# Two attention layers on one core: block-diagonal keys for the second layer's scores, and the block turn ahead of the reading of scores

## The chip, the cores and the metric

One core of a Trainium2 chip runs the whole program in one launch. The metric is device time in microseconds; the kernel before has a median of 1815.4 us over three runs (1813.83 to 1820.91). The engines are TensorE (PE; its weight loads are shown as PEld), VectorE (DVE), ScalarE (ACT), GpSimd (POOL) and SyncE (SP), whose queue issues nearly all DMAs.

## The reference

Sixteen sequences of 256 tokens, model width 256, all in FP32. Three attentions follow each other, called A, B and C here, each with 16 heads, and then an MLP:

```
A: q = x Wq + bq, k = ctx Wk + bk, v = ctx Wv + bv       (heads of 64)
   x = LN(softmax(mask(q k^T / 8)) v Wo + bo + x) * gamma + beta
B: self-attention on x, heads of 16, with a mask:  x = LN1(x + attention(x, x) o_w + o_b)
C: cross-attention to ctx, heads of 16, no mask:   x = LN2(x + attention(x, ctx) co_w + co_b)
   x = LN3(x + relu(x lin1_w + lin1_b) lin2_w + lin2_b)
```

A is the first layer; B, C and the MLP are the second. All biases, scales and masks come as inputs, and none is left out.

## The kernel before, in words

**Bodies and streams.** The kernel works on several sequences at once. A *body* takes one step of each of five streams: x (first projections), a (attention A), b (B), c (C), m (MLP), each on another sequence. Four starting bodies fill this pipeline; twelve *full* bodies run all five streams; a last body with an order of its own empties it.

**Places.** Heads are handled two at a time, as *pairs*; there are eight pairs in each of A, B and C, so 24 in a full body. Each has a *place* in a fixed order: A0 to A5, B0, B1, C0, C1, B2, B3, A6, A7, C2, C3, B4 to B7, C4 to C7. Two pairs, an even and the odd one behind it, make a *quad*. `schedule` writes down the steps, `Line.advance` (line 80) those of a place: S (scores of this pair), R (reciprocals of the pair before), D (block turn of the pair two places back, only of even pairs in full bodies), L (the load of its blocks back from DRAM), T0 (PE turns the first head of an odd pair three places back), jobs (projections, layer norms, DMAs, listed by hand in `after`), W (weighing of a quad whose odd pair is four places back, in odd places), T1 (the second head's turn), X (exponentials of this pair), AV (evacuation of W). Each engine walks through the same list and takes the steps that concern it, in that order. So PE runs S, T0, jobs, T1 in an even place and S, jobs, W in an odd one.

**A pair's way.** PE writes scores of 2 heads x 2 query halves into two of three PSUM banks that rotate (`scores`, line 749). VectorE reads them (`extremes`, line 1057): it scales, adds the mask, writes them to `prob` in SBUF and keeps the row extreme; four instructions, a semaphore `masked` after each two. PE's next scores wait until the first half of the pair before is read (line 766). ScalarE takes exponentials with row sums (line 893). VectorE takes reciprocals (line 1078), GpSimd multiplies (`normalize`, line 1178), two instructions a pair. Then the probabilities have to be transposed for the weighing. An odd pair is turned by PE with an identity (line 778), and ScalarE copies it out. An even pair is turned by VectorE in 32 x 32 blocks into `blocks` (`turn_blocks`, line 1083, two instructions); SP then *spills* the blocks to DRAM with the block rows in another order (line 586, four DMAs) and later loads them back as `prob_b` (line 597). Weighing (line 801) needs both.

**Scores of the second layer.** Heads are 16 wide. Queries and keys are split into a high and a low part in F32R (FP32 rounded so that PE takes it in one pass), and four products of parts are stacked along the contraction, 64 rows a head. So `q4` and `k4` hold, for each pair, head 0 in partitions 0 to 63 and head 1 in 64 to 127. `save_keys`, `spread_keys` and their like (lines 554 to 584) send the parts through DRAM, one DMA of 1 MB for the keys of an attention. PE then uses two row tiles of 64 x 128 side by side: for each query half and each head one matmul with 64 rows and 256 key columns, each head into its own bank. Those of A are alike, in FP32, with two instructions for a product; the weighing uses column tiles (32 columns wide in B and C, 64 in A). All projections and turns use the whole array.

**Start.** VectorE sets a few constants (line 942 on) and then waits for the first projections.

Of the kernel before, what the change touches and what calls it, by code (L numbers as in the profile page):

```python
# [11 lines left out]
F32 = mybir.dt.float32  # L12
F32R = mybir.dt.float32r
# [4 lines left out]
P = 128  # L18
BATCH, TOK, D = 16, 256, 256
TT, DT = TOK // P, D // P  # L20
HEADS = 16
PAIRS, QUADS = HEADS // 2, HEADS // 4
# [4 lines left out]
HALF = 64  # L27
# [37 lines left out]
class Line:  # L65
# [4 lines left out]
    def __init__(self, steps, carried, blocked):  # L70
        self.steps = steps
        self.pairs = {g - len(carried): (p[1:], b) for g, (p, b) in enumerate(carried)}
        self.blocked = blocked
        self.places = 0

    def score(self, *pair):
        self.pairs[self.places] = pair, (pair[0], pair[1] // 2) in self.blocked
        self.steps.append(("S",) + pair)

    def advance(self, jobs):  # L80


        g, pairs, steps = self.places, self.pairs, self.steps

        def older(back, parity, by_blocks=None):
            pair, blocked = pairs.get(g - back, (None, None))
            return pair if pair and pair[1] % 2 == parity and by_blocks in (None, blocked) else None

        if g - 1 in pairs:
            steps.append(("R",) + pairs[g - 1][0])  # L90
        if older(BLOCKS, 0, True):
            steps.append(("D",) + older(BLOCKS, 0, True))
        if older(BLOCKS + 1, 0, True):
            steps.append(("L",) + older(BLOCKS + 1, 0, True))
        turn = older(LAG, 0, False) or older(LAG, 1)
        if turn:
            steps.append(("T0",) + turn)
        steps.extend(jobs)
        weigh = older(LAG + 1, 1)
        quad = weigh and (weigh[0], weigh[1] // 2, weigh[2])  # L100
        if quad:
            steps.append(("W",) + quad)
        if turn:
            steps.append(("T1",) + turn)
        if g in pairs:
            steps.append(("X",) + pairs[g][0])
        if quad:
            steps.append(("AV",) + quad)
        self.places += 1
# [230 lines left out]
def program(nc, io):  # L340
    with ExitStack() as ctx:
        def sb(name, shape, dt=F32):
            return ctx.enter_context(nc.sbuf_tensor(name, shape, dt))

        def sem(name):
            return ctx.enter_context(nc.semaphore(name))
# [35 lines left out]

        k_hl, q_hl = sb("k_hl", [P, 2, DT, TOK]), sb("q_hl", [P, 2, DT, TOK])

        k4 = {s: sb("k4_" + s, [P, PAIRS, TOK], F32R) for s in "BC"}
        q4 = {s: sb("q4_" + s, [P, PAIRS, TOK], F32R) for s in "BC"}
        h_t = sb("h_t", [P, FF // P, TOK])
        v1 = {s: sb("v1_" + s, [P, TT, D]) for s in "BC"}
# [25 lines left out]
        ident_ready = sem("ident_ready")  # L414
        dve_const = sem("dve_const")
        own_ready = sem("own_ready")
        mask_read = sem("mask_read")
        mask_b_ready = sem("mask_b_ready")
        pool_step = sem("pool_step")
# [43 lines left out]
        def count(b, per, n):  # L463
            return b * per + n
# [14 lines left out]
        def place(p):  # L479
            return 4 * (p // 4) + 2 * (p % 2) + (p // 2) % 2  # L480

        def score_bank(body, step, e):

            if body.full:
                return (ps_s + [ps_av])[(2 * body.place(step) + e) % 3]
            return ps_s[e]
# [18 lines left out]
        def _(sp):  # L505
# [48 lines left out]
            def save_keys(body, step):  # L554
                b = body.batch(step)
                sp.wait_ge(taken["ks"], count(b, 1, 1))
                if not (isinstance(b, int) and b == 0):
                    sp.wait_ge(spread_k["B"], count(b - 1, 16, 16))
                for part in range(PARTS):
                    sp.dma_start(k_parts["B"][0, :, part].rearrange("e r c t -> (r c) e t"),  # L560
                                 k_hl[:, part % 2]).then_inc(k_saved["B"], 16)

            def spread_keys(s, b, home):
                sp.wait_ge(k_saved[s], count(b, 16 * SAVES, 16 * SAVES))
                if s != home:
                    sp.wait_ge(scored["B"], count(b, HEADS, HEADS))
                elif s == "C" and not (isinstance(b, int) and b == 0):
                    sp.wait_ge(scored["C"], count(b - 1, HEADS, HEADS))
                kept = k_parts[s][0] if s == "B" else k_parts[s][bass.ds(b, 1)]
                rows = "e a r c t -> (e a r) c t" if s == "B" else "b e a r c t -> (b e a r) c t"  # L570
                sp.dma_start(k4[home][:, :, :].bitcast(F32), kept.rearrange(rows)).then_inc(spread_k[s], 16)

            def save_queries(s, b):
                parts = q_hl if s == "B" else k_hl
# [69 lines left out]
        def _(pe):  # L644
# [104 lines left out]
            def scores(body, step):  # L749
                _, s, p, _ = step  # L750
                b = body.batch(step)
                if s == "A":
                    pe.wait_ge(taken["q"], count(b, 4, p // 2 + 1))
                    pe.wait_ge(taken["k"], count(b, 4, p // 2 + 1))
                    q, k = q0[:, p % 4, :], k0_ctx[:, p, :]
                else:
                    pe.wait_ge(spread_k[s], count(b, 16, 16))
                    pe.wait_ge(spread_q[s], count(b, 16, 16))
                    home = HOME.get(step[3], s)
                    q, k = q4[home][:, place(p), :], k4[home][:, place(p), :]  # L760
                past = body.earlier(step, 1, lambda x: x[0] == "S")
                if past:
                    (_, s0, p0, _), b0 = past

                    same = body.full and (body.pairs.index(step) or body.before.full)
                    pe.wait_ge(masked[s0], count(b0, HEADS, 2 * p0 + (1 if same else 2)))
                if body.full and not body.before.full and step == body.pairs[0]:
                    _, s0, quad0, _ = weighing = [x for x in body.before.steps if x[0] == "W"][-1]
                    pe.wait_ge(ctx_out[s0], count(body.before.batch(weighing), QUADS, quad0 + 1))
                for t in range(TT):  # L770
                    for e in range(2):
                        r = slice(HALF * e, HALF * (e + 1))
                        last = nc.tensor.matmul(two(score_bank(body, step, e))[:, t, :], q[r, t * P:(t + 1) * P], k[r],  # L773
                                                start=True, stop=True)
                        if t == TT - 1:
                            last.then_inc(scored[s], 1)
# [83 lines left out]
        def _(act):  # L860
# [32 lines left out]
            def exps(body, step):  # L893
                _, s, p, _ = step
                b = body.batch(step)
                slot = body.slot(step, P_RING)
                for e in range(2):
                    act.wait_ge(masked[s], count(b, HEADS, 2 * p + e + 1))
                    for t in range(TT):
                        tile = prob[:, slot, e, t, :]  # L900
                        last = nc.scalar.activation(tile, tile, ACT.Exp, bias=ext[:, slot, e, t:t + 1],  # L901
                                                    scale=-1.0, accum_out=sums[:, slot, e, t:t + 1])
                    last.then_inc(exped[s], 1)
# [37 lines left out]
        def _(dve):  # L941
# [6 lines left out]
            for f in range(2):  # L948
                last = nc.vector.tensor_reduce(
                    own[:, f:f + 1], ident[:, :].rearrange("p (j f r) -> p f j r", f=2, r=DH1)[:, f],  # L950
                    AXIS.XY, ALU.add)
            last.then_inc(own_ready, 1)
            dve.wait_ge(w_in["cols"], 16)

            def constants_of_layer1():
# [10 lines left out]
            def held(value):  # L966
                return value if isinstance(value, int) else dve.to_reg(value)
# [90 lines left out]
            def extremes(body, step):  # L1058
                _, s, p, _ = step
                b = body.batch(step)  # L1060
                slot = body.slot(step, P_RING)
                if s == "A" and p == 0:
                    dve.wait_ge(mask_read, count(b, 1, 1))
                for e in range(2):
                    value = held(count(b, HEADS, 2 * p + e + 1))
                    dve.wait_ge(dve_const, 1)
                    dve.wait_ge(scored[s], value)
                    for t in range(TT):
                        mask = {"A": mask_a[:, t, :], "B": mask_b[:, t, :],
                                "C": zero[:, :].to_broadcast([P, TOK])}[s]  # L1070
                        last = nc.vector.tensor_tensor_reduce(  # L1071
                            out=prob[:, slot, e, t, :], in0=two(score_bank(body, step, e))[:, t, :], in1=mask,
                            scale=-SCALE[s], scalar=BIG, op0=ALU.add, op1=ALU.min,
                            accum_out=ext[:, slot, e, t:t + 1])
                    last.then_inc(masked[s], 1)
# [159 lines left out]
```

## Time and profile before

| | |
|---|---|
| runs shown | 1813.83, 1815.40, 1820.91 us; median 1815.4 |
| profiled execution | 1820.59 us; its span 1818.4 us |
| granted clock of PE, mean | 0.988 |
| busy: PE, PEld, DVE, ACT, POOL | 1714.5, 1284.8, 1270.7, 1190.7, 985.4 us |
| DMA | 324.11 MB, mean 178 GB/s |
| scores, line 773: matmuls of A, B, C | 1024, 544, 480 instructions |
| block turn, line 1093 | 288 instructions, 676 ns each |

The span runs from the first to the last instruction; the time of the execution is 2.2 us longer. Matmuls are pipelined: an instruction's shown duration is longer than the time by which it holds back the next, and differences of starts tell the pace.

### The profile page before, as it was taken

The page shows a single profiled execution, that of the slowest core. Times are in us where ns is not written, and L with a number is a line of the kernel's source. Part 1 is how long each engine was busy: PE and PEld are TensorE (multiplying, and loading weights), DVE is VectorE, ACT ScalarE, POOL GpSimd, SP SyncE. Part 2 cuts the span into 40 slices and gives each one's busy share as a digit, 9 for nine tenths or more (in the row PEclk, how much of TensorE's full clock was granted, in tenths as well). Part 3 has the DMA queues.
Part 4 walks back from the last instruction along what each step waited for, and adds up shares of the span by engine and source line. Part 5 has one row for each costly group of instructions (what it writes and reads, how often), then busy time and mean ns, then how long its engine had stood idle before and what let it go on. Part 6 is the DMA issues. An engine that isn't in the chain of part 4 may idle for free.

```text
span 1818.4 us, 36921 instructions
## 1 busy us (share of the span) xinstructions
PE 1714.5 (94%) x11328; PEld 1284.8 (71%) x11328; DVE 1270.7 (70%) x4778; ACT 1190.7 (65%) x3985; POOL 985.4 (54%) x1014
## 2 busy tenths in 40 slices
PE   8999999999999999999999999999999999998887
PEld 6777677777777777677777767777777777776556
DVE  4465766786768778676877858687786867667763
ACT  4374866667676666767666666776667677566752
POOL 2252745547465564747556464655647465455742
PEclk9999999999999999999999999999999999998899
DMA  7222226685766768576676847668575766613010
GB/s 252 89 97 100 82 79 216 181 279 158 238 192 203 251 172 277 163 249 185 204 250 175 280 134 240 207 192 264 179 253 158 242 214 175 198 65 134 30 58 12
DMA packets 215696, 324.11 MB, mean 178 GB/s; under 512 B 22992, under 2 KB 184144, under 8 KB 207056
## 3 DMA queue, kind: packets, MB, share of 16 engines
q1 hardware_dynamic: 215360, 321.73, 56.3%
q8 instruction: 95, 1.56, 0.4%
q14 instruction: 97, 0.79, 0.1%
q10 hardware_dynamic: 144, 0.03, 0.0%
HBM read 170.68 MB, written 150.99 MB: 177 GB/s over the span
## 4 chain that ended last, share of the span: by engine, by line
PE 77%; DMA 7%; DVE 6%; ACT 5%; SPq 3%; issue 2%; POOL 0%; POOLq 0%; DVEq 0%; ACTq 0%
PE ps_g L654 45%; PE ps_t L797 10%; PE ps_s L773 8%; PE ps_t L820 8%; DMA prob_b<-p_kept 4%; ACT prob L901 3%; DMA p_kept<-blocks 3%; PE ps_av L773 3%; PE ps_av L820 3%; DVE prob L1071 2%; SPq L595 1%; SPq L578 1%; PE ps_g L660 1%; DVE prob_b L1102 1%; DVE blocks L1093 1%
## 5 line engine op out<-in xcount | busy, mean ns | idle before, releaser
L1182 POOL TENSOR_TENSOR prob<-prob,recip 128x512 f32<-128x512 f32 x768 | 788.2, 1048 | 668.4 <-DVE recip L1081 668.1
L901 ACT ACTIVATE prob<-prob,ext 128x256 f32<-128x256 f32 x1536 | 757.2, 499 | 11.9 <-DVE ext L1071 11.5
L911 ACT ACTIVATE prob_t<-ps_t 128x512 f32<-128x512 f32 x384 | 226.4, 594 | 397.2 <-PE ps_t L797 396.5
L797 PE MATMUL ps_t<-ident,prob 128*128 128x128 f32 x1920 | 304.1, 283 | 7.2 <-DVE prob_b L1102 5.4
L901 ACT ACTIVATION_READ_ACCUMULATOR prob<-prob,ext 128x1 f32 x1536 | 295.6, 192 | 0.0
L797 PEld LDWEIGHTS ps_t<-ident,prob 128*128 128x128 f32 x1920 | 216.7, 142 | 93.3 <-issue 49.7
L1071 DVE CUSTOM_DVE_ANT_0 prob<-ps_s,mask_a 128x256 f32<-128x256 f32 x392 | 145.4, 421 | 84.0 <-PE ps_s L773 70.6
L1093 DVE STREAM_TRANSPOSE blocks<-prob 128x512 f32<-128x512 f32 x288 | 183.9, 676 | 3.1 <-POOL prob L1182 2.2
L1071 DVE CUSTOM_DVE_ANT_0 prob<-ps_s,zero 128x256 f32<-128x256 f32 x392 | 144.4, 418 | 47.0 <-PE ps_av L773 39.6
L1071 DVE CUSTOM_DVE_ANT_0 prob<-ps_s,mask_b 128x256 f32<-128x256 f32 x368 | 136.0, 417 | 24.3 <-PE ps_s L773 14.7
L773 PE MATMUL ps_s<-k_ctx,q 64*128 64x256 f32 x784 | 144.8, 402 | 5.5 <-DVE ext L1071 3.1
L654 PE MATMUL ps_g<-wo,k_ctx 128*128 128x256 f32 x512 | 121.0, 392 | 22.6 <-ACT k_ctx L920 21.6
L654 PE MATMUL ps_g<-x_t,wq 128*128 128x256 f32 x512 | 124.3, 386 | 5.8 <-DMA wq<-L_xattn_Wq 5.8
L1071 DVE DVE_READ_ACCUMULATOR2_ANT ext<- 128x1 f32 x1536 | 126.7, 82 | 0.0
L654 PEld LDWEIGHTS ps_g<-wo,k_ctx 128*128 128x128 f32 x512 | 97.2, 194 | 40.5 <-issue 26.1
L654 PE MATMUL ps_g<-c_t,wk 128*128 128x256 f32 x512 | 125.6, 388 | 0.0
L654 PE MATMUL ps_g<-x_t,wl 128*128 128x256 f32 x512 | 123.1, 384 | 1.2 <-ACT x_t L880 1.2
L654 PE MATMUL ps_g<-wv,c_t 128*128 128x256 f32 x512 | 121.0, 379 | 0.0
L654 PE MATMUL ps_g<-wl,h_t 128*128 128x256 f32 x512 | 116.8, 383 | 2.0 <-issue 2.0
L773 PEld LDWEIGHTS ps_s<-k_ctx,q 64*128 64x128 f32 x784 | 87.5, 186 | 32.6 <-issue 28.9
L654 PEld LDWEIGHTS ps_g<-x_t,wq 128*128 128x128 f32 x512 | 94.9, 192 | 19.4 <-issue 6.4
L654 PEld LDWEIGHTS ps_g<-wl,h_t 128*128 128x128 f32 x512 | 96.2, 192 | 14.9 <-issue 2.7
(104 smaller groups left out, 2967.7 us busy)
## 6 DMA issues: line engine op xcount, KB each, us to landing
p_kept<-blocks SPq DMA_DIRECT2D x576, 128.0 KB, 2.5
prob_b<-p_kept SPq DMA_DIRECT2D x144, 512.0 KB, 3.4
k_parts_C<-k_hl SPq DMA_DIRECT2D x64, 256.0 KB, 3.1
k_parts_B<-k_hl SPq DMA_DIRECT2D x64, 256.0 KB, 3.0
q_parts_B<-q_hl SPq DMA_DIRECT2D x64, 256.0 KB, 3.4
k_B<-k_parts_B SPq DMA_DIRECT2D x16, 1024.0 KB, 7.4
q_B<-q_parts_B SPq DMA_DIRECT2D x16, 1024.0 KB, 7.2
q_parts_C<-k_hl SPq DMA_DIRECT2D x64, 256.0 KB, 4.9
```

The source lines that it names most:

```text
L578: sp.dma_start(q_parts[s][:, part].rearrange("e r c t -> (r c) e t"), parts[:, part // 2]).then_inc(q_saved[s], 16)
L595: sp.dma_start(by_key[q], blocks[q * SLOT:(q + 1) * SLOT, :, :]).then_inc(spilled, 16)
L654: last = nc.tensor.matmul(out, lhs[i], rhs[i], start=i == 0, stop=i == n - 1)
L660: last = nc.tensor.transpose(ps[:, d, t * P:(t + 1) * P], src[:, t, d * P:(d + 1) * P], ident[:, :])
L773: last = nc.tensor.matmul(two(score_bank(body, step, e))[:, t, :], q[r, t * P:(t + 1) * P], k[r], start=True, stop=True)
L797: last = nc.tensor.transpose(two(ps_t[e])[:, kt, qt * P:(qt + 1) * P], src[:, e, qt, kt * P:(kt + 1) * P], ident[:, :])
L820: return nc.tensor.matmul(out, w, turned_pair, start=kt == 0, stop=kt == TT - 1, **tile)
L901: last = nc.scalar.activation(tile, tile, ACT.Exp, bias=ext[:, slot, e, t:t + 1], scale=-1.0, accum_out=sums[:, slot, e, t:t + 1])
L911: nc.scalar.activation(prob_t[:, e], two(ps_t[e]), ACT.Copy).then_inc(copied_second, 1)
L1071: last = nc.vector.tensor_tensor_reduce(out=prob[:, slot, e, t, :], in0=two(score_bank(body, step, e))[:, t, :], in1=mask, scale=-SCALE[s] ...
L1093: last = nc.vector.transpose(out[:, kt], src[:, kt])
L1182: nc.gpsimd.tensor_tensor(rows, rows, recip[:, slot, e].unsqueeze(2) .to_broadcast([P, TT, TOK]), ALU.mult).then_inc(normed[s], 1)
```

## The change

Three things, and what they need. **Keys.** `k4` gets a second half: head 0's keys stand in partitions 0 to 63 of the first half, head 1's in 64 to 127 of the second, and the rest is zero, written once by VectorE. Two DMAs of half the size fill it instead of one. **Scores of B and C.** With these keys one matmul without tiles, 128 rows and 512 columns, makes both heads' scores of a query half, so there are two matmuls for a pair instead of four. A bank then holds one query half of both heads, where it held both halves of a head; reading and exponentials of B and C go through the four parts in that order, and the semaphore counts query halves. Scores of A stay as they were. **VectorE's order.** D is put into the list at the beginning of a place, ahead of S; before, it came after S and R. On SP nothing stands between the two positions. The DMA scratch in SBUF is made smaller, since `k4` grew.

```diff
+    def begin(self):
+        if self.begun == self.places:
+            self.begun += 1
+            if self.older(BLOCKS, 0, True):
+                self.steps.append(("D",) + self.older(BLOCKS, 0, True))
     def score(self, *pair):
+        self.begin()
         ...
     def advance(self, jobs):
+        self.begin()
         if g - 1 in pairs:
             steps.append(("R",) + pairs[g - 1][0])
-        if older(BLOCKS, 0, True):
-            steps.append(("D",) + older(BLOCKS, 0, True))
...
-        k4 = {s: sb("k4_" + s, [P, PAIRS, TOK], F32R) for s in "BC"}
+        k4 = {s: sb("k4_" + s, [P, 2, PAIRS, TOK], F32R) for s in "BC"}
...
-                rows = "e a r c t -> (e a r) c t" if s == "B" else "b e a r c t -> (b e a r) c t"
-                sp.dma_start(k4[home][:, :, :].bitcast(F32), kept.rearrange(rows)).then_inc(spread_k[s], 16)
+                rows = "e a r c t -> e (a r) c t" if s == "B" else "b e a r c t -> e (b a r) c t"
+                for e in range(2):
+                    sp.dma_start(k4[home][HALF * e:HALF * (e + 1), e].bitcast(F32), kept.rearrange(rows)[e]
+                                 ).then_inc(spread_k[s], 16)
...
-                    pe.wait_ge(spread_k[s], count(b, 16, 16))
+                    pe.wait_ge(halves_cleared, 1)
+                    pe.wait_ge(spread_k[s], count(b, 32, 32))
...
-                    q, k = q4[home][:, place(p), :], k4[home][:, place(p), :]
+                    q, k = q4[home][:, place(p), :], k4[home][:, :, place(p), :]
...
+                if s != "A":
+                    for t in range(TT):
+                        nc.tensor.matmul(two(score_bank(body, step, t)), q[:, t * P:(t + 1) * P], k,
+                                         start=True, stop=True).then_inc(scored[s], 1)
+                    return
...
+            for s in "BC":
+                for e in range(2):
+                    last = nc.vector.memset(k4[s][HALF * e:HALF * (e + 1), 1 - e].bitcast(F32), 0.0)
+            last.then_inc(halves_cleared, 1)
...
-                for e in range(2):
-                    value = held(count(b, HEADS, 2 * p + e + 1))
+                for i in range(2):
+                    value = held(count(b, HEADS, 2 * p + i + 1))
                     ...
-                    for t in range(TT):
+                    for j in range(2):
+                        e, t = (i, j) if s == "A" else (j, i)
                         ...
-                            out=prob[:, slot, e, t, :], in0=two(score_bank(body, step, e))[:, t, :], in1=mask,
+                            out=prob[:, slot, e, t, :], in0=two(score_bank(body, step, i))[:, j, :], in1=mask,
...
-    nc = bacc.Bacc("TRN2", target_bir_lowering=False, num_devices=1)
+    nc = bacc.Bacc("TRN2", target_bir_lowering=False, num_devices=1, dynamic_dma_scratch_size=1024)
```

## Rows read from the trace of the kernel before

**Rows 1.** Page, part 1, row of PE: busy us (share of the span) xinstructions.

```profile
PE 1714.5 (94%) x11328; PEld 1284.8 (71%) x11328; DVE 1270.7 (70%) x4778; ACT 1190.7 (65%) x3985; POOL 985.4 (54%) x1014
```

**Rows 2.** Waits, whole span: who waited for whom, us, times, longest.

```profile
DVE prob L1071 <- PE ps_s L773: 178.5, 144, 4.5
...
PE ps_g L654 <- ACT k_ctx L920: 21.6, 13, 1.7
PE ps_s L773 <- DVE ext L1071: 20.0, 23, 2.3
...
PE ps_t L820 <- DMA prob_b<-p_kept: 13.7, 12, 2.5
```

**Rows 3.** Timeline of PE, C4 and C5: start us, us, engine line op, count.

```profile
676.21 0.38 PE L820 MATMUL ps_t<-prob_t,v_C 128*32 128x256 f32 x1
676.52 0.38 PE L773 MATMUL ps_s<-k_C,q_C 64*128 64x256 f32 x1
676.74 0.28 PE L773 MATMUL ps_s<-k_C,q_C 64*128 64x256 f32 x1
676.95 0.65 PE L797 MATMUL ps_t<-ident,prob 128*128 128x128 f32 x4
677.44 1.89 PE L654 MATMUL ps_g<-c_t,wk 128*128 128x256 f32 x8
...
679.17 0.60 PE L797 MATMUL ps_t<-ident,prob 128*128 128x128 f32 x4
680.14 1.13 PE L654 MATMUL ps_g<-x_t,wq 128*128 128x256 f32 x4
```

**Rows 4.** Timeline of four engines, places C4 to C7.

```profile
680.58 0.52 ACT L901 ACTIVATE prob<-prob,ext 128x256 f32<-128x256 f32 x1
...
682.68 0.18 DVE L1081 RECIPROCAL recip<-sums 128x4 f32<-128x4 f32 x1 [0.85 <-ACT prob L901]
...
682.94 2.04 POOL L1182 TENSOR_TENSOR prob<-prob,recip 128x512 f32<-128x512 f32 x2 [1.53 <-DVE recip L1081]
...
683.71 0.42 DVE L1071 CUSTOM_DVE_ANT_0 prob<-ps_av,zero 128x256 f32<-128x256 f32 x1 [0.27 <-PE ps_s L773]
...
685.18 1.27 DVE L1093 STREAM_TRANSPOSE blocks<-prob 128x512 f32<-128x512 f32 x2
686.38 0.65 DVE L983 TENSOR_TENSOR q<-ps_g,columns 128x512 f32<-128x512 f32 x1
...
686.25 0.38 PE L773 MATMUL ps_s<-k_C,q_C 64*128 64x256 f32 x1
```

**Rows 5.** Timeline of VectorE and PE: reading of A7, then scores of C2.

```profile
753.19 0.42 DVE L1071 CUSTOM_DVE_ANT_0 prob<-ps_av,mask_a 128x256 f32<-128x256 f32 x1 [2.79 <-PE ps_s L773]
...
754.11 0.35 PE L773 MATMUL ps_s<-k_C,q_C 64*128 64x256 f32 x1
```

**Rows 6.** Timeline of GpSimd and PE: places A7 and C2.

```profile
754.87 4.04 POOL L1182 TENSOR_TENSOR prob<-prob,recip 128x512 f32<-128x512 f32 x4 [0.90 <-DVE recip L1081]
...
758.50 0.60 PE L797 MATMUL ps_t<-ident,prob 128*128 128x128 f32 x4
```

**Rows 7.** Timeline of GpSimd and PE: places A5, B0 and C1.

```profile
721.65 2.17 POOL L1182 TENSOR_TENSOR prob<-prob,recip 128x512 f32<-128x512 f32 x2 [1.71 <-DVE recip L1081]
...
725.26 0.60 PE L797 MATMUL ps_t<-ident,prob 128*128 128x128 f32 x4
...
733.66 0.50 PE L773 MATMUL ps_s<-k_C,q_C 64*128 64x256 f32 x4
```

**Rows 8.** Timeline of PE: the first scores of the program.

```profile
14.30 1.14 PE L773 MATMUL ps_s<-k_ctx,q 64*128 64x256 f32 x8 [0.64 <-ACT k_ctx L888]
```

**Rows 9.** Timeline of SP's queue: places A1 to A3.

```profile
703.61 0.67 SPq L571 DMA_DIRECT2D k_B<-k_parts_B  x1
705.50 3.12 SPq L595 DMA_DIRECT2D p_kept<-blocks  x4
...
714.20 2.76 SPq L578 DMA_DIRECT2D q_parts_C<-k_hl  x4
```

More of the change, by code:

```diff
@@ L73, in __init__, with older @@
         self.blocked = blocked
-        self.places = 0
+        self.places = self.begun = 0
+    def older(self, back, parity=None, by_blocks=None):
+        pair, blocked = self.pairs.get(self.places - back, (None, None))
+        return pair if pair and parity in (None, pair[1] % 2) and by_blocks in (None, blocked) else None
+    def begin(self):
[3 more added lines that the diff above has]
+                self.steps.append(("D",) + self.older(BLOCKS, 0, True))
     def score(self, *pair):
+        self.begin()
         self.pairs[self.places] = pair, (pair[0], pair[1] // 2) in self.blocked
@@ L80, in advance @@
     def advance(self, jobs):
[L83 to L87, printed above, removed]
+        g, pairs, steps, older = self.places, self.pairs, self.steps, self.older
+        self.begin()
         if g - 1 in pairs:
             steps.append(("R",) + pairs[g - 1][0])
-        if older(BLOCKS, 0, True):
-            steps.append(("D",) + older(BLOCKS, 0, True))
         if older(BLOCKS + 1, 0, True):
@@ L416, in program @@
         own_ready = sem("own_ready")
+        halves_cleared = sem("halves_cleared")
         mask_read = sem("mask_read")
@@ L557, in save_keys @@
                 if not (isinstance(b, int) and b == 0):
-                    sp.wait_ge(spread_k["B"], count(b - 1, 16, 16))
+                    sp.wait_ge(spread_k["B"], count(b - 1, 32, 32))
                 for part in range(PARTS):
@@ L896, in exps @@
                 slot = body.slot(step, P_RING)
-                for e in range(2):
-                    act.wait_ge(masked[s], count(b, HEADS, 2 * p + e + 1))
-                    for t in range(TT):
+                for i in range(2):
+                    act.wait_ge(masked[s], count(b, HEADS, 2 * p + i + 1))
+                    for j in range(2):
+                        e, t = (i, j) if s == "A" else (j, i)
                         tile = prob[:, slot, e, t, :]
@@ L1063, in extremes @@
                     dve.wait_ge(mask_read, count(b, 1, 1))
-                for e in range(2):
-                    value = held(count(b, HEADS, 2 * p + e + 1))
+                for i in range(2):
+                    value = held(count(b, HEADS, 2 * p + i + 1))
                     dve.wait_ge(dve_const, 1)
                     dve.wait_ge(scored[s], value)
-                    for t in range(TT):
+                    for j in range(2):
+                        e, t = (i, j) if s == "A" else (j, i)
                         mask = {"A": mask_a[:, t, :], "B": mask_b[:, t, :],
```

## The prediction

> **What bounds the kernel now.** I read the page's shares first: PE is busy 94% of the span [rows 1], but a busy PE is not yet a PE at its peak, so the next views were the waits and then PE's timeline, instruction by instruction. The waits [rows 2] show that in most of the span PE waits for little: 21.6 us for k_ctx before the output projection, 20.0 us for VectorE to read scores, 13.7 us for the block transposes to come back from DRAM. VectorE waits 178.5 us for scores: it has room, which the change wants to fill. PE's timeline [rows 3] shows what the busy share hides. Eight FP32 matmuls of 256 columns stand from 677.44 to 679.17, 0.216 us each; four turns by PE from 676.95 to 677.44, 0.109 us each (the first is 0.055 late). Around scores there are gaps that no wait explains. After the last weighing round at 676.21 (0.216 us long, to 676.43) the scores' weights begin at 676.52 and their first matmul 0.11 later, at 676.63: 0.20 us lost. After scores the next untiled weights start 0.10 us late and are exposed for 0.10 more. A turn followed by a projection shows none of it. So PE's issue order sets the pace in the steady bodies, and the switches between tiled and untiled matmuls are part of it.
>
> **The change on PE.** The rate of an untiled F32R matmul of 512 columns is in no row. Lower bound: F32R at one column per cycle. From the second scoring round at 676.74 to the next weights at 676.95 are 0.21 us; from the FP32 weighing round at 676.21 to the weights at 676.52 are 0.31 [rows 3]. So an F32R round of 256 columns is 0.10 to 0.11 us shorter than the 0.216 of FP32, that is 0.11, and 512 columns cost 0.216; below that nothing in the trace goes. Upper bound: the FP32 rate, 0.43. I take 0.216, since these rounds are F32R themselves; a pair then costs 2 x 0.216 = 0.43.
>
> An odd pair comes after a turn by PE and before a projection: four turns from 679.17 end at 679.61; the projection's weights start at 680.14, its first product 0.10 later [rows 3]. The scores hold PE for 0.63 us; after the change 0.43: gain 0.20. An even pair comes after column-tiled weighing, so its entry switch stays: before, 676.43 to 677.00 (677.44 less four turns), 0.57 to 0.58; after, 0.20 + 0.43 = 0.63: loss 0.05.
>
> The Trainium skill (TensorEngine Tiling, Theoretical Speedup) gives a contraction of at most 64 rows up to 2x from two row tiles, so giving the tiles up doubles the stream: +0.21 us a pair by that alone. The rows agree on the stream (0.11 a round against 0.216), but add gaps of 0.20 that untiled scores after a turn would not pay; by the rule alone the odd pair would lose where the rows let it gain.
>
> **The change on VectorE.** The block turn stands ahead of the reading of scores in even places. No work is added, but it waits for GpSimd's multiplication of that pair, and behind it now stand the reading, the reciprocal of the pair before, and all jobs of the place. PE's next scores wait until the first bank is read: reading starts at 753.19, the next scores' weights at 754.11, their product at 754.23, 1.04 us later [rows 5].
>
> Place C6 shows the price [rows 4]. The exponentials of C4 start at 680.58 (PE's turn in that place stands at 679.17), the reciprocal follows at 682.68, GpSimd multiplies from 682.94 to 684.98. Before, reading of C6 starts at 683.71, ahead of the end of this; the block turn at 685.18 waits for nothing. Now the turn starts at 685.08, the next instruction 1.20 later (685.18 to 686.38 in the rows), so reading starts at 686.28 and C7's product can't start before 687.32. Before it started at 686.36 (weights at 686.25). From PE's turn in place C4 this chain takes 8.15 us; PE's own work to C7's scores takes 7.19 before and 7.19 - 0.20 (C5) + 0.05 (C6) - 0.21 (C7's own entry) = 6.83 after. It has no more slack, but holds PE 1.32 us. C7 then takes 0.43, and PE goes on at 687.75; before, it went on 0.43 after 686.36, at 686.79 (exit switch included). So PE leaves this place 0.96 us behind.
>
> Place C2 repeats it [rows 6]: the multiplication of A6 ends half way through the row, at 756.91; turn from 757.0, reading of C2 from 758.2, C3's product at 759.24. PE's turn starts at 758.50 (0.06 later after an even pair), is over at 758.99: 0.25 held, and the pair ends 0.11 behind instead of 0.15 ahead. At B0 [rows 7] multiplication ends at 723.82, reading starts at 725.1, B1 at 726.15 against 725.70: 0.45 held. In C0 the same sum, with B0's reciprocal after B1's reading, lets C1 go about 0.1 us before PE comes (its weights were at 733.66). In the other even places the turn falls into a wait for scores, or PE comes no earlier than the reading allows.
>
> **Other edits.** Four memsets of 2048 elements a partition on VectorE: by the block turn's rate (1.27 us for 1024 [rows 4]) 10 us at the very start. The first scores stand at 14.30 and wait for ScalarE's k, not for VectorE's q [rows 8], so 4 us are left for constants and q. If none of it were hidden it would cost 10, if all, 0; I take 0, since that wait is the nearest row. Splitting the keys' DMA adds one issue of 0.67 us on SP per spread [rows 9]; the spill behind it starts only at 705.50, 1.2 us after, and the earlier block turn moves it to about 704.9: hidden, else 0.67 on a spill whose weighing doesn't wait. The spill that PE waits for longest, A2's, stands on SP behind the saving of C's queries, which SP issues from 714.20 to 716.96 [rows 9]; an earlier turn doesn't move that, so I count nothing for it. Semaphores per bank instead of per head, the order of exponentials and the scratch size: the same instructions, cost 0; the first bank is scored about 0.2 us earlier than both were, which VectorE doesn't use while it turns.
>
> **The sum.** There are 12 full bodies, each with eight odd and eight even pairs of B and C. Odd: B7, C1, B3 gain 3 x 0.20 = 0.60; C5 and C7 are in the chain at C6 (+0.96, C6 with them); C3 +0.11 (C2 with it); B1's delay and gain lie in the wait for the load-back behind it, B5's in the waits for prob_t and k_ctx. Even: C4, C0, B2, B4 lose 0.20; B0 is taken up by a wait for a layer norm, B6 by that for k_ctx. Together -0.60 + 0.96 + 0.11 + 0.20 = +0.67 us a batch, 12 x 0.67 = +8.0. The load-back waits stay: 0. The first and last bodies turn no blocks and wait for reading anyway: 0, within 2 either way. Against the profiled execution: 1820.6 + 8.0 = 1828.6. That execution lies 5.2 above the median of the runs shown (1815.4), so about **1823 us**.
>
> **Rivals.**
> - *The turn is covered.* If PE arrives at C7, C3 and B1 no earlier than reading allows, only the tiles count: six odd pairs x 0.20 - six even x 0.05 = 0.90 a batch, -10.8: 1805. For it: VectorE's 178.5 us of waiting. Against: at C6 that wait is only 0.27.
> - *Slower: the chain from PE's turn to the next scores is longer than 8.15 us*, since GpSimd also has residual rows in these places. From 0.1 us on it binds at C1 and B3 too; at 0.3 four places cost 1.2 a batch, +14: 1837. Against: GpSimd's pair of multiplications takes 2.04 to 2.17 in all rows.
> - *The earlier turn frees the load-back.* Nearly all of PE's 13.7 us go: 1810. For it: VectorE turns earlier by the reading and what it waits before. Against: SP's queue.
> - *Streaming isn't won back.* The gaps stay or a pass is doubled: 12 pairs a batch at +0.21 on PE, +30: 1845. By the Trainium skill's rule above (TensorEngine Tiling), taken alone, this would be the case. Against: a turn followed by a projection has no gap.
>
> **Numbers.** Forecast 0.47 (its own range 1816 to 1830), covered 0.23, longer chain 0.17, load-back 0.08, streaming 0.05. The range, 1801 to 1837, reaches to both rivals' times and leaves out the streaming case and the ends of the others. A measurement of this kernel tells about 0.5% (9 us) from no change. Faster (under 1806.3): three quarters of the covered case and a little of the load-back, 0.20. Slower: the part of the forecast over 1824.5, the longer chain, streaming: 0.37. Within: 0.43.
>
> **What would show it.** F32R matmuls of 512 columns 0.216 us apart, and no gap from a turn to scores; an average over 0.4 would be the streaming case. VectorE's block turn waiting for GpSimd's multiplication some 100 us in all, its wait for scores down by as much; PE's wait for reading up from 20.0 to over 35 us, at C7, C3 and B1. If that wait doesn't rise, the forecast is wrong toward 1805; if it rises past 50, toward 1837.

## The result, and the profile after

The changed kernel takes 1837.5 us (median) where the kernel before took 1815.5 beside it: ratio 1.0107, 95% interval 1.0068 to 1.0147. Run again in five rounds (e12_after_again, below) it took 1839.2 against 1813.5: ratio 1.0155, 1.0129 to 1.0181. It is slower by 1.1 to 1.5%, some 20 to 28 us, where +8 was forecast. The profiled execution took 1838.8 us, with a span of 1837.0.

The waits of the kernel after, whole span (who waited for whom: us, times, longest), to be read against [rows 2]:

```profile
DVE blocks L1114 <- POOL prob L1203: 99.9, 80, 2.2
...
DVE prob L1092 <- PE ps_s L788: 71.4, 37, 4.0
...
DVE blocks L1114 <- DMA p_kept<-blocks: 59.5, 27, 4.6
...
PE ps_s L782 <- DVE ext L1092: 25.9, 32, 2.3
...
PE ps_t L835 <- DMA prob_b<-p_kept: 22.6, 19, 2.1
...
DVE prob L1092 <- PE ps_s L782: 20.2, 21, 4.4
...
PE ps_g L663 <- ACT k_ctx L936: 16.4, 13, 1.3
...
PE ps_t L835 <- DVE v L1006: 8.2, 12, 0.8
...
PE ps_s L788 <- DVE ext L1092: 4.4, 7, 0.8
...
PE ps_av L782 <- DVE ext L1092: 3.7, 7, 0.6
```

Three of these were forecast: VectorE's block turn waits for GpSimd (100 us, in words "some 100"), VectorE's waits for scores fall (from 178.5 + 62.4 us, with a second row of the same view, to 103.9 in all), and PE's wait for the reading rises from 20.0 to 25.9 + 4.4 + 3.7 = 34.0. Two were not: VectorE's block turn also waits 59.5 us for the spill of the turn before it, and PE's wait for the load-back goes from 13.7 up to 22.6.

Place C6 and the scores of C7 after it, on PE, VectorE and GpSimd, to be read against [rows 3, 4]:

```profile
582.76 0.60 PE L812 MATMUL ps_t<-ident,prob 128*128 128x128 f32 x4
584.02 0.47 PE L782 MATMUL ps_s<-k_C,q_C 128*128 128x512 f32 x1 [0.67 <-DVE ext L1092]
584.33 0.40 PE L782 MATMUL ps_av<-k_C,q_C 128*128 128x512 f32 x1
584.57 1.89 PE L663 MATMUL ps_g<-c_t,wk 128*128 128x256 f32 x8
```

```profile
581.90 1.30 DVE L1114 STREAM_TRANSPOSE blocks<-prob 128x512 f32<-128x512 f32 x2 [1.57 <-POOL prob L1203]
582.54 0.67 DVE L1114 STREAM_TRANSPOSE blocks<-prob 128x512 f32<-128x512 f32 x1
583.13 0.38 DVE L1092 CUSTOM_DVE_ANT_0 prob<-ps_av,zero 128x256 f32<-128x256 f32 x1
```

```profile
579.83 2.04 POOL L1203 TENSOR_TENSOR prob<-prob,recip 128x512 f32<-128x512 f32 x2 [0.42 <-DVE recip L1102]
```

(The 582.54 row is the second half of the turn, which the row above it counts as well.) GpSimd's multiplication ends at 581.87, the turn starts at 581.90, the reading at 583.13, PE's scores of C7 at 584.02, and PE has been free since 583.19. Over all ten steady batches the time from PE's turn in C4 to C7's first product is 8.05 us, in every one of them. (As in the prediction, a product is counted from some 0.09 us behind the start of its row, when its weights are in.)

SP's queue over A1 to A3 of a steady batch, to be read against [rows 9]:

```profile
602.19 0.66 SPq L611 DMA_DIRECT2D prob_b<-p_kept  x1
602.89 1.34 SPq L579 DMA_DIRECT2D k_B<-k_parts_B  x2
604.32 2.92 SPq L604 DMA_DIRECT2D p_kept<-blocks  x4
607.28 0.47 SPq L592 DMA_DIRECT2D q_B<-q_parts_B  x1
...
614.14 0.32 SPq L611 DMA_DIRECT2D prob_b<-p_kept  x1
614.52 3.23 SPq L587 DMA_DIRECT2D q_parts_C<-k_hl  x4
617.85 2.80 SPq L604 DMA_DIRECT2D p_kept<-blocks  x4
```

The load-back at 614.14 is A0's. It waits for the spill issued from 604.32 on, whose last part lands at 614.13: 9.8 us. In the ten steady batches this step takes 9.0 to 10.1 us; before it took 6.5 to 7.9. SP's queue works in order, so the saving of C's queries and the spill of A2 stand behind that load-back: the queries' first DMA is issued 11.6 us after the first key DMA here, 10.6 in [rows 9]. The first scores of the program stand at 14.24 (14.30 in [rows 8]): the memsets and the extra constants delay nothing.

### The profile page after: what moved, and what is told of

Same layout as the page of the kernel before. It is cut to its first block, busy times and chain, and to the rows that moved or that the text cites. A ratio compares the mean times of both kernels' runs of the same rounds, so it can differ in the third digit from the quotient of the medians.

```text
span 1837.0 us, 36189 instructions
## 1 busy us (share of the span) xinstructions
PE 1711.3 (93%) x10816; PEld 1296.5 (71%) x10816; DVE 1293.0 (70%) x4782; ACT 1198.2 (65%) x3985; POOL 985.9 (54%) x1014
## 4 chain that ended last, share of the span: by engine, by line
PE 55%; DVE 12%; DMA 11%; ACT 7%; SPq 7%; issue 5%; POOL 3%; DVEq 0%; POOLq 0%; ACTq 0%
PE ps_g L663 32%; DMA p_kept<-blocks 7%; PE ps_t L812 7%; DVE prob L1092 6%; PE ps_t L835 5%; ACT prob L917 4%; DMA prob_b<-p_kept 4%; PE ps_s L782 3%; SPq L587 3%; POOL prob L1203 3%; PE ps_s L788 3%; PE ps_av L835 3%; SPq L604 2%; PE ps_av L782 1%; DVE res_ln L1067 1%
## 5 line engine op out<-in xcount | busy, mean ns | idle before, releaser
L812 PE MATMUL ps_t<-ident,prob 128*128 128x128 f32 x1920 | 294.1, 278 | 6.3 <-DVE prob_b L1123 5.2
L812 PEld LDWEIGHTS ps_t<-ident,prob 128*128 128x128 f32 x1920 | 228.1, 141 | 93.8 <-issue 48.3
L663 PE MATMUL ps_g<-wo,k_ctx 128*128 128x256 f32 x512 | 116.4, 381 | 17.4 <-ACT k_ctx L936 16.4
L663 PEld LDWEIGHTS ps_g<-wo,k_ctx 128*128 128x128 f32 x512 | 95.8, 190 | 33.7 <-issue 20.9
L663 PEld LDWEIGHTS ps_g<-c_t,wk 128*128 128x128 f32 x512 | 95.0, 191 | 16.9 <-issue 4.3
```

Source lines behind the costliest of these rows:

```text
L663: last = nc.tensor.matmul(out, lhs[i], rhs[i], start=i == 0, stop=i == n - 1)
L812: last = nc.tensor.transpose(two(ps_t[e])[:, kt, qt * P:(qt + 1) * P], src[:, e, qt, kt * P:(kt + 1) * P], ident[:, :])
```

## Experiments

All ratios are to the kernel before, on the same chip, in five rounds.

| kernel | scores | turn | key DMAs | us | ratio (95%) |
|---|---|---|---|---|---|
| e1_tiles | untiled | last | lower, upper 64 | 1818.7 | 1.0029 (1.0012 to 1.0046) |
| e2_order | tiled | first | one | 1830.2 | 1.0093 (1.0075 to 1.0112) |
| e5_halves | tiled | last | lower, upper 64 | 1837.1 | 1.0123 (1.0098 to 1.0147) |
| e9_alternate | tiled | last | even, odd | 1810.8 | 0.9999 (0.9973 to 1.0025) |
| e7_tiles_alternate | untiled | last | even, odd | 1797.1 | 0.9918 (0.9886 to 0.9949) |
| e8_after_alternate | untiled | first | even, odd | 1819.9 | 1.0041 (1.0021 to 1.0061) |
| e6_order_two_blocks | tiled | first | one | 1829.2 | 1.0097 (1.0065 to 1.0130) |
| e10_turn_first_in_part | untiled | first in 7 of 12 | even, odd | 1797.2 | 0.9921 (0.9893 to 0.9948) |
| e11_turn_after_reading | untiled | after reading | even, odd | 1799.3 | 0.9924 (0.9897 to 0.9952) |
| e12_after_again | untiled | first | lower, upper 64 | 1839.2 | 1.0155 (1.0129 to 1.0181) |

There is no time for e4_two_blocks, the changed kernel with two buffers for the block turns, for which SBUF has no room; e6_order_two_blocks asks the same of e2_order.

### The change taken apart: tiles, order, key DMAs

**e1_tiles**, on the changed kernel:

```diff
             self.begun += 1
-            if self.older(BLOCKS, 0, True):
-                self.steps.append(("D",) + self.older(BLOCKS, 0, True))
...
             steps.append(("R",) + pairs[g - 1][0])
+        if older(BLOCKS, 0, True):
+            steps.append(("D",) + older(BLOCKS, 0, True))
```

> The changed kernel, with the block turn back in its old place (after the reading and the reciprocal); the block-diagonal keys, the untiled scores and the two key DMAs stay. Theory 1 (the order of VectorE costs all of the loss; the key DMAs are hidden, as forecast): only the tiles' gain is left, 12 x 0.90 = 10.8 off 1815.5, so about 1805, and TensorE waits no more for block transposes than before (13.7 us). Theory 2 (the key spread in two halves delays the spill of A0 and its load-back, by about 1.1 us a batch on TensorE): -10.8 + 12 x 1.1 = +2.4, so about 1818, and TensorE's wait for the block transposes stays near 22 us. Theory 3 (untiled scores lose): the loss stays, 1830 or more.

**e2_order** is the opposite edit on the kernel before: `("D",)` is appended ahead of `("S",)`, not behind `("R",)`.

> The kernel before, with one edit: in even places VectorE's block turn is issued ahead of the reading of the scores. Keys, tiles and key DMA as before. Theory 1 (order costs all): the loss of the whole change plus the tiles' gain that this kernel lacks, 1837 + 10.8 = 1848. Theory 2 (order costs only the held readings, 2.0 us a batch less what falls into waits behind it, and the load-backs' delay is the key DMAs'): 12 x 1.2 to 12 x 2.0 = 14 to 24, so 1830 to 1839, and TensorE's wait for the block transposes stays near 14 us.

**e5_halves**, on the kernel before:

```diff
-sp.dma_start(k4[home][:, :, :].bitcast(F32), kept.rearrange(rows)).then_inc(spread_k[s], 16)
+for e in range(2):
+    half = slice(HALF * e, HALF * (e + 1))
+    sp.dma_start(k4[home][half].bitcast(F32), kept.rearrange(rows)[half]).then_inc(spread_k[s], 16)
```

> The kernel before, with one edit: the keys of B and C are spread by two DMAs of 64 partitions each in place of one of 128; the same bytes into the same tile, tiles and order as before. Theory 1 (hidden, as forecast): 1814 to 1818, the wait for block transposes near 13.7 us. Theory 2 (the halves land later and hold up SP, the spill of A0 and two load-backs): the load-back of A0 had 0.9 us to spare, its issue and landing come 1.4 + 2.3 us later, so 1 to 2 us a batch less what the next wait takes up: 1825 to 1835, and the wait for block transposes over 22 us.

All three times came out by theory 2, e5's a little beyond its range: the two key DMAs alone, the edit that I had priced at nothing, cost 1.2%, 22 us, as much as the whole change. PE's wait for the load-back, in e1, e2 and e5 (one row from each):

```profile
PE ps_t L835 <- DMA prob_b<-p_kept: 29.5, 18, 3.0
```

```profile
PE ps_t L827 <- DMA prob_b<-p_kept: 9.6, 10, 1.9
```

```profile
PE ps_t L822 <- DMA prob_b<-p_kept: 28.8, 18, 4.0
```

It doubles where the keys come in two halves (more than e1's theory had, 29.5 for some 22) and does not rise where only the order is changed.

### What it is about the two DMAs

The DMAs of the keys (KB each, median us from issue to landing), before and then in e5_halves:

```profile
k_B<-k_parts_B SPq DMA_DIRECT2D x16, 1024.0 KB, 7.4
q_B<-q_parts_B SPq DMA_DIRECT2D x16, 1024.0 KB, 7.2
k_C<-k_parts_C SPq DMA_DIRECT2D x15, 1024.0 KB, 6.1
```

```profile
k_B<-k_parts_B SPq DMA_DIRECT2D x32, 512.0 KB, 7.4
q_B<-q_parts_B SPq DMA_DIRECT2D x16, 1024.0 KB, 8.9
k_C<-k_parts_C SPq DMA_DIRECT2D x30, 512.0 KB, 7.3
```

Half the bytes take as long as the whole or longer. By the trace's packet records of ten steady spreads of C's keys (1280 packets of 8 KB in each kernel), a packet takes 0.31 us (median) before and 0.60 in e5_halves and in the changed kernel. From first issue to last landing a spread of C takes 6.0 us before, 8.6 in e5; one of B 7.4 and 9.7. Is it the two DMAs, or the partitions that they write?

**e9_alternate**, on e5_halves: `half = slice(e, P, 2)`, so the same two DMAs of 64 partitions write the even and the odd ones.

> The kernel before, with the keys spread by two DMAs as in e5_halves, but one to the even partitions and one to the odd ones in place of the lower and the upper 64; bytes, packets of 8 KB, tiles and order as there. Theory P (a DMA to 64 neighbouring partitions writes at half rate: in the changed kernel its 8 KB packets took 0.59 us each where the whole spread's took 0.31): packets back to 0.31 to 0.40, the spread complete 7.4 to 8 us after its first issue where it took 9.7 in e5_halves, and the time back at 1811 to 1818. Theory Q (two DMAs in place of one cost it, by the second issue on SP and the second set of packets): 1830 to 1840, as e5_halves.

The DMAs of e9_alternate, and PE's wait for the load-back in it:

```profile
k_B<-k_parts_B SPq DMA_DIRECT2D x32, 512.0 KB, 6.2
q_B<-q_parts_B SPq DMA_DIRECT2D x16, 1024.0 KB, 7.5
k_C<-k_parts_C SPq DMA_DIRECT2D x30, 512.0 KB, 5.4
```

```profile
PE ps_t L822 <- DMA prob_b<-p_kept: 6.9, 9, 1.5
```

Packets are back at 0.31, the spread of B at 7.45, the time at that of before; the spread of C takes 6.6, some 0.5 longer than as one DMA. Theory P holds: the second issue costs nothing that the time shows (0.9973 to 1.0025), the choice of partitions does. The Trainium skill (SBUF — State Buffer, Door 1: The DMA port swizzle) says that the lower 64 partitions are reached through only 8 of 16 ports and the upper 64 through the other 8, so that a DMA to either runs at about half the rate; the packets' 0.60 against 0.31 agree. The Trainium skill (SBUF — State Buffer, Can I just issue two DMAs to hit both halves?) says that two such DMAs serialize; 8.2 to 9.7 us from first issue to last landing, against 6.0 to 7.4, agree. For two DMAs to alternate partitions e9 shows nothing of the kind: 7.45 us, packets at 0.31.

### The change without its DMA fault, and the best version

**e7_tiles_alternate** and **e8_after_alternate** are e1_tiles and the changed kernel with the two heads' rows on alternate partitions; the columns of the weights and the layout in DRAM are ordered to match (`a d r e c t`, where the row is `a d r e`):

```diff
-sp.dma_start(k4[home][HALF * e:HALF * (e + 1), e].bitcast(F32), kept.rearrange(rows)[e]
+sp.dma_start(k4[home][e:P:2, e].bitcast(F32), kept.rearrange(rows)[e]
...
-    last = nc.vector.memset(k4[s][HALF * e:HALF * (e + 1), 1 - e].bitcast(F32), 0.0)
+    last = nc.vector.memset(k4[s][:, e].bitcast(F32), 0.0)
```

> As e1_tiles (block-diagonal keys, untiled scores, VectorE in its old order), with the rows of the two heads of a pair on alternate partitions (by the order of the weights' columns, and of the keys and queries in DRAM to match), so that the two key DMAs write the even and the odd partitions; the four memsets clear both halves whole and SP waits for them once. Theory P: the halves' cost goes, and with the tiles' gain of 10.8 off 1812.9 it takes about 1802 (1794 if the costs of e5_halves and e1_tiles simply add); TensorE's wait for block transposes back near 14 us. Theory Q: 1816 to 1822, as e1_tiles.

> The changed kernel whole (block turn first), with the heads' rows on alternate partitions as in e7_tiles_alternate. Theory P: what is left is the order's cost (17 us in e2_order) less the tiles' gain (10.8): 1815 to 1822, and VectorE's wait for the spill of the blocks down from 59.5 us to the 25 of e2_order. Theory Q: 1833 to 1840.

Both by theory P. e7 beats both kernels: 0.9918. So the untiled scores alone are worth 0.8%, 15 us (9 to 21 by the interval), and the change as it was forecast, without the DMA fault, costs 0.41%. The order costs 1.0041 / 0.9918, or 1.2%; the halves on top of that 1.0155 / 1.0041, or 1.1% (0.7% by the 1.0107 of the first section). The waits of e8_after_alternate:

```profile
DVE blocks L1115 <- POOL prob L1204: 107.6, 87, 2.2
...
DVE blocks L1115 <- DMA p_kept<-blocks: 28.2, 16, 3.8
PE ps_s L783 <- DVE ext L1093: 25.0, 32, 2.3
...
PE ps_t L836 <- DMA prob_b<-p_kept: 10.3, 9, 1.9
```

Half of VectorE's wait for the spill went with the halves (59.5 to 28.2). Does the rest matter? This was asked of the tiled kernel, e2_order.

**e6_order_two_blocks**: e2_order with `blocks` as `[P, 2, 4, ...]`, turn n into half n % 2, and a semaphore for each half.

> e2_order (the kernel before with the block turn first) with two buffers for the block turns, a semaphore for each, and the smaller DMA scratch of the changed kernel to make room: a turn waits no more for the spill before it (24.9 us in e2_order). Theory A (the order's cost is the wait for GpSimd's multiplication, with the readings and TensorE's next scores behind it): no change against e2_order, 1827 to 1832, and TensorE's wait for the reading stays at 29 us. Theory B (the wait for the spill is a good part of it): 5 to 10 us come back, 1820 to 1825.

Theory A: the row "blocks <- DMA" is gone from the waits (24.9 us in e2), and the time stays at +0.97% (+0.93% in e2). PE's wait for the reading is the same:

```profile
DVE blocks L1100 <- POOL prob L1189: 122.1, 84, 2.2
DVE prob L1078 <- PE ps_s L780: 108.6, 83, 4.5
...
PE ps_s L780 <- DVE ext L1078: 29.4, 38, 2.3
```

A large wait on an engine that is held by another just behind it costs nothing: what went from the DMA appeared under GpSimd (105.4 in e2, 122.1 here).

### Where the order costs

**e10_turn_first_in_part**, on e8_after_alternate:

```diff
+LATE_TURN = {("B", 0), ("C", 2), ("B", 4), ("C", 4), ("C", 6)}
...
-        self.begin()
+        if pair[:2] not in LATE_TURN:
+            self.begin()
         self.pairs[self.places] = pair, ...
```

with `begin()` behind the reciprocal in `advance`, for those five.

> As e8_after_alternate (untiled scores, rows on alternate partitions, block turn first), but in places B0, C2, B4, C4 and C6 the turn goes back behind the reading and the reciprocal. By the traces of e7 and e8, TensorE waits longer with the turn first only at C7 (0.88 us a batch), B1 (0.44), C5 (0.30), C3 (0.17), all behind an even place where the turn waited or delayed the reading, and at B5 (0.36, for a late copy of v in B4). Theory 1 (those five places are the whole of the order's cost, 1.24%): as e7_tiles_alternate, 1795 to 1800 against before at 1811. Theory 2 (the order costs everywhere through VectorE's backlog and later transfers): half or more of the 22 us stays, 1808 or more.

**e11_turn_after_reading**: in e7_tiles_alternate the block turn goes between reading and reciprocal.

> As e7_tiles_alternate, with the block turn between the reading and the reciprocal of the pair before. The reading is no longer held, but the reciprocal, and with it GpSimd's multiplication of the odd pair and TensorE's turn two places later, comes 1.3 us later in even places. Theory 1 (only the reading's delay costs): as e7, 1795 to 1800, or a little less as the load-back of A1, for which TensorE waits 1.0 us a batch, starts earlier. Rival (a held reciprocal costs as much, by a later turn on TensorE): 1805 to 1815.

Theory 1 in both: 0.9921 and 0.9924, as e7. The waits of e10:

```profile
DVE blocks L1117 <- POOL prob L1206: 54.9, 53, 2.2
...
DVE blocks L1117 <- DMA p_kept<-blocks: 19.9, 11, 3.7
PE ps_s L785 <- DVE ext L1095: 16.9, 19, 2.3
```

VectorE still waits 75 us in its turns, and it costs nothing, since PE's wait for the reading is back at 16.9 (18.0 in e7). So it is the turn ahead of the reading in these five places that costs; and it brings nothing elsewhere, since no version with an earlier turn is faster than e7. That a held reciprocal would cost as much (the rival of e11) is refuted, so what costs is the reading that is held. The profiled executions of e10 and e11 (1801.5 and 1806.6 us) lie above their medians, so differences between these three are not read.

**e12_after_again** is the changed kernel once more, for the interval in the first section.

> The changed kernel itself, for a narrower interval beside the other runs: 1.0107 of before so far (1.0068 to 1.0147). If the parts add, e8_after_alternate's +0.41% and the halves' +1.2% of e5_halves give 1.016; by the first runs 1.011.

The parts add: 1.016 expected from e8 and e5, 1.0155 measured (1.0107 in the first section).

## Why the prediction was right and wrong

Holds of PE per batch, worked out from the starts of PE's instructions in the steady batches, less the 0.216 or 0.109 us that each round takes; for the products, the gaps and the pairs (first, second and eighth row) from the ends that the profile shows for them, since the first product's row starts with its weights:

| term | forecast | measured |
|---|---|---|
| 512-column F32R product | 0.216 | 0.234 first to second, 0.217 second to next (160 pairs of e8) |
| gap from a turn to scores; from scores on | 0 | 0.02; 0.00 (0.21 and 0.20 before) |
| PE's turn in C4 to C7's product | 8.15 (PE's own 6.83) | 8.05 in e8 and after (6.91 in e7) |
| PE held at C5 and C7, e8 | 0 and 1.32 | 0.29 and 0.88 |
| PE held at C3, B1, e8 | 0.25, 0.45 | 0.17, 0.43 |
| tiles alone | -10.8 us | -15 us (e7) |
| tiles and order together | +8.0 us | +7.4 us (0.41% of 1810.5, e8; 3.8 to 11) |
| odd pair, even pair of B and C | -0.20, +0.05 | -0.16, +0.08 (e7) |
| the two key DMAs | 0 | +20 us in the change (1.0155 / 1.0041), +22 alone (e5) |

**Right: the tiles.** No gap is left on either side of odd pairs, and the streaming rival (1845), with the rule of the Trainium skill behind it (TensorEngine Tiling, Theoretical Speedup), taken alone, is out: the stream does double, 0.11 to 0.22 us a round, but the pair is cheaper. The eight odd and eight even pairs give 0.6 us a batch, 8 x (0.16 - 0.08), some 8 us. The measured 15 are more; the forecast's 10.8 lies within their interval. Where the rest comes from is not shown. The wait for the load-back at B1 is lower in e7's profile (1.35 to 1.01 us a batch), but in that of e9_alternate, whose time is as before, PE's wait for the load-back is lower still (6.9 us in all, 10.3 in e7, 13.7 before). The granted clock may have a part in it (below).

**Right: the chain through GpSimd.** The step that the block turn waits for the multiplication, the reading for the turn and PE for the reading came out in place and size. Its part at C5 was missed: C4's reading is late too, so PE already stands there for 0.29 and less at C7. Missed as well: v's copy in B4 comes later behind the turn, 0.36 a batch at B5, which the shorter wait for k_ctx behind it (1.88 to 1.50) gives back. The order costs 22 us on top of the tiles; my steps gave 8.0 + 10.8 = 18.8. So the sum of these two came out, +7.4 for +8.0, with some luck: both terms were measured 4 us larger than forecast, with opposite sign, and neither difference is clear of the noise.

**Wrong: "Splitting the keys' DMA adds one issue of 0.67 us on SP per spread ... hidden", and from it "the load-back waits stay: 0".** I priced the issue and took the transfer as the same bytes in the same time. The transfer was the cost: C's and B's spreads land some 2 us later in the changed kernel, and in A1 that traffic lies right on the load-back in front of it and on A0's spill behind it. In the steady batches of the changed kernel A0's spill takes 9.0 to 10.1 us from its first issue to its last landing; with the rows on alternate partitions (e8) 7.1 to 8.6. (That its issue stands 1.4 us behind its turn, 0.03 before, is the earlier turn's doing, as much in e8.) Before, A0's load-back was issued 0.3 to 1.7 us after that spill had landed; in the changed kernel it waits for the landing in every steady batch, and the spill of A2 stands behind it on SP. PE now stands some 0.75 us a batch longer at the end of A5 (the weighing of A0 and A1) and some 0.55 longer at the end of B1 (of A2 and A3) than in e8. The term that I weighed and left at nothing, the load-back, was the right place to look; the rival had only its fall in it, not its rise. VectorE's longer waits for the spill (59.5 us, 28.2 in e8) follow from the same late spill; e6 took 24.9 us of that kind away and gained nothing.

**The threshold.** PE's wait for the reading reached 34.0 us in the changed kernel where over 35 was named, 29.9 in e8. The waits view puts only part of the holds under it; the starts of PE's instructions give 1.8 us a batch, some 21 us, at C7, B1, C5 and C3 with what follows them.

**Left out: the granted clock.** The prediction has no term for it. In the profile before, PE's clock falls from the 2.4 to the 1.2 GHz level three times in the full bodies, each time right behind a standstill of PE:

```profile
453.64 5.38 PE L654 MATMUL ps_g<-wo,k_ctx 128*128 128x256 f32 x16 [1.72 <-ACT k_ctx L920]
...
459.82 3.72 PE L654 MATMUL ps_g<-wo,k_ctx 128*128 128x256 f32 x16
```

Sixteen products take 1.7 us longer right behind the standstill than the next sixteen (granted clock 0.67 and 1.00 over them). There are five such falls in e5's profile, behind waits for k_ctx and for the load-back, and none in those of e7 and e8. Over all runs the mean granted clock is 0.9896 before and 0.9928 in e7 beside it, 0.9888 before and 0.9852 in e5. If PE sets the pace throughout, that is some 6 us of e7's 15 and some 6 of e5's 22 (an estimate, 0.0032 and 0.0036 of the time). So a standstill can cost more than its length; no run here separates the two.

The time, 1837.5, lies just above the upper end of the range, 1837, and e12's 1839.2 a little more, for a reason that none of the cases there had. That it is close to the longer chain's 1837 is chance: that chain is not what happened (8.05, not over 8.15).

## What to carry to other kernels

A DMA that is split is not the same transfer: look at which partitions each part writes, and at what shares the queue with it, before calling it hidden; if a tile must be filled in two parts, let each take every second partition. An operation moved ahead of a reading on an in-order engine costs what it waits for, wherever the next engine waits for that reading, and is free elsewhere, so it can be moved place by place. A wait's size says little: 75 us of VectorE's cost nothing in e10, and a rise of 9 us in PE's (20.9 to 29.9, e7 to e8) went with 22 us of time.

## What the runs showed of the hardware

- A DMA of 64 neighbouring partitions (lower or upper half) moved its 8 KB packets in 0.60 us each; one of 128 partitions, or of 64 alternate ones, in 0.31.
- Two DMAs to alternate partitions took about as long as one to all 128: 7.45 against 7.43 us for B's keys, 6.6 against 6.0 for C's, and the same kernel time (0.9999).
- An untiled F32R product of 512 columns follows a turn by PE with 0.02 us between them; tiled scores lost 0.21 there and 0.20 at their end.
- The falls of PE's granted clock in the full bodies (18 in twelve profiles, none to five in each) all stood within 1.2 us of the end of a standstill of PE of 1.7 to 4.0 us; 16 FP32 products took 5.38 us behind one, 3.72 later. Most standstills of that length had no fall behind them.
